# A decoder layer on eight cores: three cross projections with split weights, and six attention biases added as rows

**Profiler page.** One profiled execution on the slowest core, in us unless ns is written; L12 is line 12 of the kernel. 1 busy time (PEld: TensorE's weight loads), 2 busy tenths in 40 slices (PEclk: granted clock), 3 DMA queues, 4 the chain that ended last, 5 costly groups with the idle time before them and its releaser, 6 DMA issues.

```text
span 376.0 us, 6015 instructions; the slowest of 8 cores (375.1 to 376.0 us)
## 1 busy us (share of the span) xinstructions
PE 360.1 (96%) x2098; PEld 299.2 (80%) x2098; DVE 232.1 (62%) x592; ACT 204.2 (54%) x416; POOL 119.8 (32%) x112
## 2 busy tenths in 40 slices
PE   6699999998999999989999999999999999999997
PEld 4256676886765677678879999997999999999995
DVE  2588847653594668784755455445542748688976
ACT  1356565642857766674867567447644685231110
POOL 2414747657355454684003012003030036300000
PEclk9999999999999999999999999999999999999999
DMA  6997351920664331026796524331627155999920
GB/s 185 269 251 215 80 173 28 269 66 0 127 167 127 113 112 56 1 84 134 157 230 160 135 83 123 83 83 35 164 61 239 29 168 151 239 312 330 331 75 13
DMA packets 21021, 53.18 MB, mean 141 GB/s; under 512 B 2816, under 2 KB 8064, under 8 KB 20864
## 3 DMA queue, kind: packets, MB, share of 16 engines
q1 hardware_dynamic: 20992, 52.80, 50.6%
HBM read 52.58 MB, written 0.21 MB: 140 GB/s over the span
## 4 chain that ended last, share of the span: by engine, by line
PE 81%; DVE 5%; ACT 4%; DMA 4%; POOL 3%; issue 1%; SPq 1%; ACTq 0%
PE banks L1460 16%; PE banks L215 14%; PE banks L1433 14%; PE banks L1707 8%; PE banks L1444 5%; PE banks L1716 4%; PE banks L974 4%; DMA spare<-ctx_wk_dram 4%; PE banks L630 3%; PE banks L665 2%; POOL krs L191 2%; PE banks L1471 1%; PE banks L1486 1%; PE banks L659 1%; PE banks L1487 1%
## 5 line engine op out<-in xcount | busy, mean ns | idle before, releaser
L1372 DVE TENSOR_TENSOR PT_lo<-banks,PT_hi 125x512 fp32r<-125x512 f32 x42 | 27.8, 685 | 36.9 <-ACT PT_hi L1276 36.8
L1460 PE MATMUL banks<-PT_hi,c_c_hi 125*128 125x256 f32 (+1 forms) x144 | 44.4, 308 | 0.2 <-issue 0.2
L1276 ACT ACTIVATE PT_hi<-banks 125x512 fp32r<-125x512 f32 x42 | 23.9, 595 | 37.3 <-PE banks L1444 37.3
L1460 PE MATMUL banks<-PT_lo,c_c_hi 125*128 125x256 f32 (+1 forms) x144 | 43.3, 301 | 0.0
L1460 PE MATMUL banks<-PT_hi,c_c_lo 125*128 125x256 f32 (+1 forms) x144 | 43.3, 300 | 0.0
L199 DVE TENSOR_REDUCE kss<-sq 125x4 f32<-125x512 f32 x48 | 32.3, 679 | 13.6 <-ACT sq L173 13.5
L1333 POOL TENSOR_TENSOR c_c_lo<-sq,c_c_hi 125x768 fp32r<-125x768 f32 x8 | 14.8, 1848 | 72.5 <-ACT c_c_hi L1309 72.5
L173 ACT ACTIVATE sq<-banks 125x512 f32<-125x512 f32 x48 | 28.7, 601 | 15.8 <-PE banks L215 15.7
L191 POOL TENSOR_TENSOR krs<-kss,mhalf 125x16 f32<-125x16 f32 x12 | 36.3, 3024 | 1.0
L1433 PE MATMUL banks<-cT_hi,q_hi 128*128 128x500 f32 x84 | 34.3, 408 | 0.0
L1433 PE MATMUL banks<-cT_hi,q_lo 128*128 128x500 f32 x84 | 32.8, 391 | 0.0
(11 more groups left out here) (278 smaller groups left out, 867.7 us busy)
## 6 DMA issues: line engine op xcount, KB each, us to landing
w<-w_dram SPq DMA_DIRECT2D x24, 512.0 KB, 6.2
stageT<-ctxT_dram SPq DMA_DIRECT2D x15, 250.0 KB, 5.9
w_in_q<-w_dram SPq DMA_DIRECT2D x7, 512.0 KB, 6.8
d_w<-w_dram SPq DMA_DIRECT2D x14, 256.0 KB, 13.8
d_w<-w_dram SPq DMA_DIRECT2D x6, 512.0 KB, 15.4
sq<-ctx_dram SPq DMA_DIRECT2D x8, 375.0 KB
stageT<-proj_w_dram SPq DMA_DIRECT2D x9, 256.0 KB, 4.1
spare<-attn_wo_dram SPq DMA_DIRECT2D x4, 512.0 KB, 6.9
```

Source lines behind the costliest of these rows:

```text
L1276: act.activation(k.PT_hi[0:TT_C, SLOT_OF[i], 4 * r:4 * r + 4, :], turned_at(i, r), ACT.Copy).then_inc(PT_hi_done, 1)
L1372: dve.tensor_tensor(k.PT_lo[0:TT_C, at[0], at[1], :], turned_at(i, r), k.PT_hi[0:TT_C, at[0], at[1], :].bitcast(F32), ALU.subtract).then_i ...
L1460: ins = pe.matmul(mixed_at(n, kc), c[:, j, kc * 128:(kc + 1) * 128], p[0:TT_C, slots(n), j, :], start=j == 0 and t == 0, stop=j == NT_C - ...
```

**Starting point.**

| | before |
|---|---|
| time, median of 3 | 378.98 us (378.57 to 379.69) |
| profiled execution: its time / its span | 377.81 us / 376.0 us |
| TensorE matmul busy | 360.1 us (96%) |
| VectorE busy | 232.1 us (62%) |
| ScalarE busy | 204.2 us (54%) |
| GpSimd busy | 119.8 us (32%) |
| granted TensorE clock, every core | 1.0 of full speed |
| chain that ended last, by engine | PE 81%, DVE 5%, ACT 4%, DMA 4%, POOL 3% |

**Reference program.**

```python
def _fp8_linear_pertensor(x, wq, w_scale, in_scale):
    xq = _div_clamp_fp8(x, in_scale)          # clip, round to bf16, then to fp8 (e4m3)
    return einsum('bsi,oi->bso', xq * in_scale, wq) * w_scale

# layer: x (16,56,256), ctx (16,1500,256)
def _L0_attn_ref(h, ...):                     # 16 heads of 128
    q = einsum('bpd,hde->bphe', h, W_Q) + b_Q     # k, v alike
    q, k = rotary(q), rotary(k)
    scores = where(causal, q k^T / sqrt(128), 0)
    w = sign(scores) * exp(abs(scores) - max(abs(scores)))
    return (w / (sum(abs(w)) + 1e-6)) v W_O + b_O
def _L0_xattn_ref(h, cond, ...):
    ln_out = ln(h)
    q = ln(fp8_linear(ln_out, wq, wq_scale, q_in_scale))    # 16 heads
    k = ln(fp8_linear(ln_out, wk, wk_scale, k_in_scale))    # 8 groups
    v = fp8_linear(ln_out, wv, wv_scale, v_in_scale)        # 8 groups
    core = gqa(q, k, v)
    qx = ln(fp8_linear(ln_out, wqx, wqx_scale, qx_in_scale))
    kx, vx = split(cond @ w_kv_x.T); xout = gqa(qx, ln(kx), vx)
    return fp8_round(concat(core, xout) / smooth) @ wproj.T * s
x = x + _L0_attn_ref(layernorm(x), ...)
x = x + _L0_xattn_ref(layernorm(x), ctx, ...)
x = x + experts(layernorm(x))                 # top 4 of 16 experts
```

**Patch.**

- The eight cross chunks of q, k and v are projected with split weights: ScalarE makes w_hi, the weights times the input scale rounded to fp32r, and VectorE makes w_lo, the rest; TensorE adds x w_hi and x w_lo, with x the values rounded to fp8 and kept as fp32r. Each chunk is thus four fp32r matmuls. The multiplication of x by the input scale is gone for these three sources. Three pairs of buffers lie in the space of q_hi and q_lo; three splits stand in the attention phase and five in the cross phase. A weight slot comes free when its w_lo is made. The four qx chunks stay as they were.
- For attention chunks 6 to 11 the bias matmul is gone. Six bias rows are loaded, broadcast to 112 partitions in two transfers, and VectorE adds them as it copies the chunk out of PSUM; before, ScalarE made that copy.
- The units of the cross phase stand at somewhat other places in the order, and one quantisation a little later. Three semaphores of the set-up are folded into one.

```diff
+FIRST_ADDED, ADDED_RUN = 6, 3
...
+NSPLIT, NPAIR = 8, 3
...
 def load_weights(sp, k, c):
-    wait(sp, k.projected, c - NW + 1)
+    if NA <= c - NW < NA + NSPLIT:
+        sp.wait_ge(k.w_lo_done, c - NW - NA + 1)
+    else:
+        wait(sp, k.projected, c - NW + 1)
     sp.dma_start(k.w[c % NW][:], k.d_w[c]).then_inc(k.w_loaded[c % NW], 16)
+
+
+class WeightSplits:
+
+
+    def __init__(self, k):
+        self.k = k
+
+    def split_hi(self, act, c):
+        k = self.k
+        slot, n = (NA + c) % NW, (NA + c) // NW + 1
+        act.wait_ge(k.w_loaded[slot], 16 * n)
+        if c == 0:
+            act.wait_ge(k.scales_done, 1)
+        if c >= NPAIR:
+            act.wait_ge(k.projected, NA + c - NPAIR + 1)
+        if c == NPAIR - 1:
+            act.wait_ge(k.values_made, NQUAD)
+        scale = k.in_scale[:, X_SOURCE[X_CHUNKS[c][0]], :]
+        for kc in range(KC):
+            ins = act.activation(k.pair_hi[c % NPAIR][:, kc, :], k.w[slot][:, kc, :], ACT.Copy, scale=scale[:, kc:kc + 1])
+        ins.then_inc(k.w_hi_done, 1)
+
+    def split_lo(self, dve, c):
+        k = self.k
+        slot = (NA + c) % NW
+        dve.wait_ge(k.w_hi_done, c + 1)
+        scale = k.in_scale[:, X_SOURCE[X_CHUNKS[c][0]], :]
+        for kc in range(KC):
+            ins = dve.scalar_tensor_tensor(k.pair_lo[c % NPAIR][:, kc, :], k.w[slot][:, kc, :], scale[:, kc:kc + 1],
+                                           k.pair_hi[c % NPAIR][:, kc, :].bitcast(F32), ALU.mult, ALU.subtract)
+        ins.then_inc(k.w_lo_done, 1)
 
 
 def weights_there(pe, k, c):
...
+A_BIAS_LOADS = (3.65, 6.5)
+A_WEIGHT_SPLITS = {"w_hi": (13.4, 14.4, 15.4), "w_lo": (14.0, 15.0, 16.0)}
...
+                if step == "bias_rows":
+                    c = FIRST_ADDED + ADDED_RUN * n
+                    sp.dma_start(k.bias_rows[:, ADDED_RUN * n:ADDED_RUN * (n + 1), :].rearrange("p c n -> p (c n)"),
+                                 k.d_attn_b[c:c + ADDED_RUN, :].rearrange("(o c) n -> o (c n)", o=1).to_broadcast([T2, ADDED_RUN * CH])).then_inc(rows_loaded[n], 16)
...
-                if step == "copy":
+                if step == "copy" and n < FIRST_ADDED:
                     i = rope_n(n)
                     act.wait_ge(k.projected, n + 1)
                     wait(act, tok_done, i - 1)
                     act.activation(biased[i % 2], k.pj[n % 2], ACT.Copy).then_inc(biased_done, 1)
-                if step == "values":
+                if step == "values" and n < FIRST_ADDED:
                     act.wait_ge(k.projected, n + 1)
                     wait(act, mixed, n // 3 - 1)
                     act.activation(k.v[n // 3 % 2][:].rearrange("p h e -> p (h e)"), k.pj[n % 2], ACT.Copy).then_inc(v_done, 1)
...
+                if step in ("copy", "values") and n >= FIRST_ADDED:
+                    dve.wait_ge(rows_loaded[(n - FIRST_ADDED) // ADDED_RUN], 16)
+                    dve.wait_ge(k.projected, n + 1)
+                    bias = k.bias_rows[:, n - FIRST_ADDED, :]
+                    if step == "copy":
+                        i = rope_n(n)
+                        wait(dve, tok_done, i - 1)
+                        dve.tensor_tensor(biased[i % 2], k.pj[n % 2], bias, ALU.add).then_inc(biased_done, 1)
+                    else:
+                        wait(dve, mixed, n // 3 - 1)
+                        dve.tensor_tensor(k.v[n // 3 % 2][:].rearrange("p h e -> p (h e)"), k.pj[n % 2], bias, ALU.add).then_inc(v_done, 1)
...
                     for kc in range(KC):
-                        pe.matmul(k.pj[n % 2], xT[:, kc, :], k.w[n % NW][:, kc, :], start=kc == 0, stop=False)
+                        ins = pe.matmul(k.pj[n % 2], xT[:, kc, :], k.w[n % NW][:, kc, :], start=kc == 0, stop=n >= FIRST_ADDED and kc == KC - 1)
+                    if n >= FIRST_ADDED:
+                        ins.then_inc(k.projected, 1)
+                        continue
                     if n == 0:
-                        pe.wait_ge(k.hot_done, 1)
...
-X_SOURCE_LAGS = {"source": -7.26, "source_q": -2.6, "source_s": -0.76}
+X_SOURCE_LAGS = {"source": -7.26, "source_q": -2.4, "source_s": -0.76}
...
+X_WEIGHT_SPLITS = {"w_hi": (0.6, 1.6, 2.6, 4.4, 4.6), "w_lo": (1.0, 2.0, 3.0, 4.75, 5.1)}
 X_UNIT_LAGS = {"k_project": -0.07, "k_square": 0.81, "k_sums": 1.76}
-X_UNIT_PARTS = ((8, -11.79, -2.68), (16, -1.66, 10.53))
+X_UNIT_PARTS = ((8, -11.79, -2.68), (6, -1.66, 1.9), (10, 2.75, 10.53))
...
-        xq = sb("xq", [128, 4, KC, T2])
+        xq_r, xq = sb("xq_r", [128, 3, KC, T2], F32R), sb("xq", [128, KC, T2])
...
-                    act.wait_ge(xq_rounded, n + 1)
-                    for kc in range(KC):
-                        ins = act.mul(xq[:, i, kc, :], xq[:, i, kc, :], k.in_scale[:, i, kc:kc + 1])
-                    ins.then_inc(xq_done, 1)
+                    if sources[n] == "x":
+                        act.wait_ge(xq_rounded, n + 1)
+                        for kc in range(KC):
+                            ins = act.mul(xq[:, kc, :], xq[:, kc, :], k.in_scale[:, i, kc:kc + 1])
...
-                    quantise(dve, link, xq[:, X_SOURCE[sources[n]]], xy[:, n], xw[:], xm[:]).then_inc(xq_rounded, 1)
+                    quantise(dve, link, xq[:] if sources[n] == "x" else xq_r[:, n], xy[:, n], xw[:], xm[:]).then_inc(xq_rounded, 1)
...
-                    pe.wait_ge(xq_done, sources.index(kind) + 1)
-                    weights_there(pe, k, NA + n)
+                    if kind == "x":
+                        pe.wait_ge(xq_done, 1)
+                        weights_there(pe, k, NA + n)
+                    else:
+                        pe.wait_ge(xq_rounded, sources.index(kind) + 1)
+                        pe.wait_ge(k.w_lo_done, n + 1)
...
-                    for kc in range(KC):
-                        ins = pe.matmul(k.pj[n % 2], xq[:, X_SOURCE[kind], kc, :], k.w[(NA + n) % NW][:, kc, :],
-                                        start=kc == 0, stop=kc == KC - 1)
+                    if kind == "x":
+                        terms = [(xq[:, kc, :], k.w[(NA + n) % NW][:, kc, :]) for kc in range(KC)]
+                    else:
+                        source = xq_r[:, sources.index(kind)]
+                        terms = [(source[:, kc, :], w[n % NPAIR][:, kc, :]) for w in (k.pair_hi, k.pair_lo) for kc in range(KC)]
+                    for i, (x, w) in enumerate(terms):
+                        ins = pe.matmul(k.pj[n % 2], x, w, start=i == 0, stop=i == len(terms) - 1)
...
+        k.bias_rows = over("bias_rows", "q_hi", [T2, NA - FIRST_ADDED, CH], 3 * KC * CH)
+        pair = 2 * KC * CH
+        k.pair_hi, k.pair_lo = ([nc.alloc_sbuf_tensor_at(f"pair_{name}{j}", [128, KC, CH], F32R, offset=start["q_hi"] + 4 * (pair * j + at))
+                                 for j in range(NPAIR)] for name, at in (("hi", 0), ("lo", KC * CH)))
```

More of the change, by code:

```diff
@@ L306, in in_order @@
     return [(name, n) for time, name, n in sorted(steps, key=lambda step: step[0])]
-A_VALUES = 1.27
+A_VALUES, A_VALUES_ADDED = 1.27, 1.46
 A_CHUNK_LAGS = {"copy": 0.68, "rotate": 1.44, "rotated": 2.05, "turn": 2.01, "turn_read": 2.06}
@@ L347, in attention_order @@
 def attention_order():
-    steps = [(-3, "turn_x", 0), (A_SCALES, "scales", 0)] + [(time, name, n) for name, times in A_CONTEXT.items() for n, time in enumerate(times)]
+    steps = [(at, name, c) for name, times in A_WEIGHT_SPLITS.items() for c, at in enumerate(times)]
+    steps += [(-3, "turn_x", 0), (A_SCALES, "scales", 0)] + [(time, name, n) for name, times in A_CONTEXT.items() for n, time in enumerate(times)]
     times = spread(*A_UNIT_PARTS)
@@ L357, in attention_order @@
         steps += [(c, "project", c)]
-        steps += [(c + A_VALUES, "values", c)] if kind == "v" else [(c + lag, name, c) for name, lag in A_CHUNK_LAGS.items()]
+        steps += [(c + (A_VALUES if c < FIRST_ADDED else A_VALUES_ADDED), "values", c)] if kind == "v" else [(c + lag, name, c) for name, lag in A_CHUNK_LAGS.items()]
         steps += [(c + lag, name, j) for name, lag in A_HEAD_LAGS.items()] if kind == "k" else []
@@ L367, in attention_loads @@
     steps += [(c - A_WEIGHT_LEAD, "weights", c) for c in range(NW, NA + NW)]
-    for name, times in (("weights", A_FIRST_WEIGHTS), ("keys", A_KEY_LOADS), ("context", A_PART_LOADS), ("out", A_OUT_LOADS)):
+    for name, times in (("weights", A_FIRST_WEIGHTS), ("keys", A_KEY_LOADS), ("context", A_PART_LOADS), ("out", A_OUT_LOADS), ("bias_rows", A_BIAS_LOADS)):
         steps += [(time, name, n) for n, time in enumerate(times)]
@@ L375, in attention_phase @@
     keys = KeyUnits(k)
+    splits = WeightSplits(k)
     with ExitStack() as ctx:
@@ L385, in attention_phase @@
         xn, xT = sb("xn", [T2, C]), sb("xT", [128, KC, T2])
-        b_raw, b_r = sb("b_raw", [HOT, CH]), k.q_lo[0:HOT].rearrange("p k b s -> p (k b s)")[:, 0:CH]
+        b_raw, b_r = sb("b_raw", [HOT, CH]), k.q_lo[0:HOT].rearrange("p k b s -> p (k b s)")[:, KC * B * NH * S - CH:]
```

(49 more changed lines are left out.)

**Predicted.** The prediction took TensorE to set the pace: 7.7 us gross gain less about 3 us given back left 4.7 us net, from 379.0 to 374.3 us, range 371.5 to 378.0 us.

**After the run.** The edit hardly moved the run time (-0.2%).

The changed kernel takes 378.0 us (median of 20 runs, 376.98 to 379.4) against 378.81 us before (median of 20, 378.03 to 379.88): a ratio of 0.998, with a 95% interval of 0.997 to 0.9989. That is 0.8 us, where 4.7 us were forecast.

The account below looks back on a forecast made before the run.

Parts of the forecast that it names:

- Four rounded matmuls cost 0.93 us where a chunk of fp32 costs 1.72 us: TensorE's eight split chunks: four fp32r matmuls replace each fp32 chunk, giving back 0.79 us each, 6.3 us together.
- Six bias matmuls give 1.4 us: TensorE: dropping six bias matmuls of 0.23 us each was to save 1.4 us.
- A split of one chunk's weights costs 1.24 us of ScalarE and 1.38 us of VectorE: Helpers: two activations of about 0.62 us and two scalar-tensor-tensor operations of about 0.69 us per chunk.
- ScalarE and VectorE have room on average: Cross phase: helpers busy 12.91 and 14.86 of 20 us in 140 to 160 us, so five splits fit on average.
- only about 3 us are given back: Estimated loss from the gain: two splits' delay (2 x 1.38 us) and a little waiting for bias adds.
- gross gain: TensorE's total saving before losses: 6.3 us from eight chunks plus 1.4 us from bias matmuls, 7.7 us.
- The gap of 0.8 us at the start of the cross phase: TensorE's 0.81 us gap in 110 to 120 us: already waits for a helper chain, a faster TensorE waits longer.
- The slow side, 382.4 us: Cross phase: VectorE sets the pace, five splits (6.9 us) and bias adds (4.2 us) land on the chain; slower: chance 0.07.

**Why the forecast of 4.7 us came out as 0.8 us.**

**The main cause.** Splitting the weights shortened TensorE's eight cross projections by 6.3 us, but five of the eight splits were put into VectorE's and ScalarE's queues in the first 23 us of the cross phase, ahead of work that TensorE waits for. There VectorE went from 13.89 to 19.83 us busy and ScalarE from 16.44 to 20.52 us, and TensorE's waits in the phase grew from 2.6 to 7.3 us, by 4.7 us. With these five splits left out (the chunks multiplied with the split weights of others), and units and quantisation as in the change, the kernel took 373.75 us against 379.03 us, a ratio of 0.9866 where the whole change has 0.998. So the five splits cost 1.1% of 379 us, 4.3 us. Of these, 3.5 us show on a core that kept its clock: from the first to the last cross chunk it took 45.71 us without the five splits and 49.25 us with them. The other 0.8 us fit the second cause.

**The second cause.** The longest of the new waits is 2.9 us, for the second cross chunk, which TensorE has to transpose and VectorE and ScalarE have to normalise first. It is followed by a stretch at half clock, in five of eight cores of the profiled execution. Core spans with a full clock average 373.5 us, those with one such loss 374.6 us, and the kernel is timed by the slowest of eight cores. With twelve useless matmuls put into that wait, which left the transposition where it was (11.76 us behind the start of the first cross chunk, against 11.79 us), no profiled core lost clock there, 35% of the core spans lay below full clock instead of 83%, and the ratio was 0.9951 (0.9931 to 0.9972).

Point by point:

- *Four rounded matmuls cost 0.93 us where a chunk of fp32 costs 1.72 us.* Right: the chain shows 0.93 us. The Trainium skill, "FP8 and Floating Point Precision", section "TensorE Precision Notes", counts four passes for true FP32; the trace agrees, since two fp32 matmuls took 1.72 us and two rounded ones take half of 0.93 us, about a quarter.
- *Six bias matmuls give 1.4 us.* Nearly right. With the bias rows alone, the way from attention chunk 5 to the first cross chunk is 75.74 us instead of 77.0 us, 1.2 to 1.3 us for the six bias matmuls. With the splits too, that stretch takes 76.3 us, so another 0.6 us is gone; 0.3 us of it is a new wait of TensorE for GpSimd's part of a split of the context, the rest was not traced.
- *A split of one chunk's weights costs 1.24 us of ScalarE and 1.38 us of VectorE.* A little low: two activations of 725 ns and two operations of 746 ns are 1.45 and 1.49 us by their medians.
- *ScalarE and VectorE have room on average, so only about 3 us are given back: two splits' delay on VectorE and a little for the bias adds.* This is the step that failed: about 6.9 us were given back (7.7 us of gross gain, 0.8 us measured). The room was read from a late stretch, 140 to 160 us, where VectorE was 74% busy, and set against a phase of some 50 us, while the five splits lie in the first 23 us. But the average would have misled there too, since VectorE was only 60% busy in those 23 us before the change. What counts is the order: the w_lo of chunk 3, for one, stands ahead of the statistics of chunk 1, which TensorE needs sooner, and ScalarE's halves, which the sum left out, delay TensorE as well: with VectorE's five halves left out and ScalarE's kept, the kernel took 375.39 us, 1.6 us more than with both out. Given back were about 5.2 us in the cross phase (6.3 us saved, 1.1 us kept on a core with full clock), 0.7 us in attention (1.4 us saved, 0.7 us kept), and, on cores with the clock drop, 0.9 to 1.0 us more.
- *The gap of 0.8 us at the start of the cross phase shows a chain that a faster TensorE waits longer for.* Right, and the most useful line of the forecast, but the growth of the gap was not priced. It grew to 2.9 us. With VectorE's half of just two splits moved behind the statistics it fell to 1.4 us, and the ratio was 0.9943 (0.9918 to 0.9968).
- *The granted clock.* The forecast said nothing of it, so its loss stood at nothing. All eight cores were at 1.000 in the execution that was profiled before, and a new wait of almost 3 us was a reason to doubt that they would stay there. The Trainium skill, "TensorE: Matmul & The Clock Gate", section "HAM oscillation — how this bites in real kernels", warns of idle gaps of TensorE that send it back to the lower clock. The traces here agree that an idle gap can do it: the clock fell behind the gap of 2.9 us in five of the changed kernel's eight cores and not in the other three, and in no profiled core behind the same gap filled, or behind one of 1.4 us at this place.
- *The slow side, 382.4 us, if all added work lands on the chain.* It did not come about: of the 1.4 us saved in attention, the three splits there and the bias adds together took back 0.7 us, and in the cross phase 5.2 of 6.3 us were taken back, not more than was saved.

What stays open: of the 5.2 us lost in the cross phase, 0.5 us are not in any wait that the profile lists, and 1.6 us stay lost with the five splits left out (45.71 us, where 50.39 - 6.3 us would be 44.1 us). These may be the chain of statistics and softmax that stood there before and that a shorter TensorE stream meets sooner, or the new places of the units and the quantisation, which were not tried apart from the splits.

**What to carry to other kernels.**

Price work that is moved to a helper engine in the stretch where it will stand, by what is queued behind it there, and not by the helper's average room. A wait already in the trace, even a short one (0.8 us here), can name the chain that takes the next saving. In an order fixed by hand, put work that is needed late (here the w_lo of chunk 3) behind work that is needed soon (the statistics of chunk 1, which TensorE's next transposition waits for): moving two such steps took the ratio from 0.998 to 0.9943. And look at the granted clock of every core when TensorE gets a new gap, since the slowest core is timed.

**What the runs showed of the hardware.**

- A gap of TensorE of 2.9 us can be enough for the granted clock to fall to half behind it: it did in five cores of eight, and in none when the gap was filled with matmuls that serve nothing. Those did not cost time (ratio 0.9951 against 0.998). With two of VectorE's w_lo steps moved behind the statistics, one core of eight fell to half clock at 164 us, behind gaps of 0.6 and 1.0 us, which the other seven passed at full clock. What decides which core falls is not shown.
- A small GpSimd operation was held up beside a large VectorE one. The product that makes the shift of the normalisation takes 0.20 us in the trace before, and 0.81 us when it starts at 114.02 us, while VectorE runs a w_lo operation of two SBUF operands from 113.36 to 114.77 us. All ten of these products on core 7 (duration ns min/median/max, first and last start), before, in the changed kernel, and with VectorE's five w_lo steps left out:

```profile
L890 POOL TENSOR_TENSOR b_hsh<-b_hnm,b_hrs x10: 198/200/203, 112.4 to 162.2; 112x4 f32<-112x4 f32 x10
```

```profile
L964 POOL TENSOR_TENSOR b_hsh<-b_hnm,b_hrs x10: 198/256/805, 108.5 to 158.7; 112x4 f32<-112x4 f32 x10
```

```profile
L966 POOL TENSOR_TENSOR b_hsh<-b_hnm,b_hrs x10: 198/200/255, 111.8 to 160.2; 112x4 f32<-112x4 f32 x10
```

The Trainium skill, "SBUF — State Buffer", section "Who interferes with whom", says that a VectorE instruction with two inputs in SBUF contends with a GpSimd instruction that reads SBUF. The traces agree, since the GpSimd operation ended at 114.83 us, just behind the VectorE pair, and is short again without the pair. The delay of 0.6 us lies on the chain of the 2.9 us wait.
